# Second pass of group norm, 1x1 conv and cosine gate: the conv on four 64x64 quarters of the array

**Profile.** One profiled execution on the slowest core, in us unless ns is written; L12 is line 12 of the kernel. 1 busy time (PEld: TensorE's weight loads), 2 busy tenths in 40 slices (PEclk: granted clock), 3 DMA queues, 4 the chain that ended last, 5 costly groups with the idle time before them and its releaser, 6 DMA issues.

```text
span 2136.2 us, 58158 instructions
## 1 busy us (share of the span) xinstructions
PE 1919.1 (90%) x23628; PEld 1161.6 (54%) x23628; DVE 1893.8 (89%) x1920; ACT 875.8 (41%) x1467; POOL 620.1 (29%) x733
## 2 busy tenths in 40 slices
PE   5777777777778889999999999999999999999997
PEld 5676766766777534444444444444444444444443
DVE  6787877878788599999999999999999999999998
ACT  0110100101101255555555555555555555555554
POOL 6666756667566111111111111111111111111100
PEclk9999999999999899999999999999999999999999
DMA  9999999999999399999999999999999999999985
GB/s 373 398 393 392 399 376 387 383 389 396 376 388 362 133 333 375 337 387 380 391 384 382 389 382 392 378 386 383 380 386 394 384 381 386 384 380 389 383 341 216
DMA packets 209145, 791.99 MB, mean 371 GB/s; under 512 B 16256, under 2 KB 16256, under 8 KB 208896
## 3 DMA queue, kind: packets, MB, share of 16 engines
q0 software_dynamic: 134400, 503.36, 63.5%
q1 hardware_dynamic: 74624, 286.77, 33.1%
HBM read 521.63 MB, written 268.44 MB: 370 GB/s over the span
## 4 chain that ended last, share of the span: by engine, by line
PE 48%; DVE 20%; DMA 15%; issue 10%; POOL 5%; ACT 2%; DVEq 1%; ACTq 0%; POOLq 0%
PE banks L561 26%; PE banks L574 10%; DMA tiles_in<-in_x,run_of_row 10%; DVE turned_or_y L962 7%; PE banks L593 7%; DVE turned_or_y L748 6%; DVE piece_x L968 5%; DMA turned_or_y<-in_x,run_of_row 4%; PE banks L408 4%; POOL tiles_in L346 4%; ACT turned_or_y L702 2%; POOL turned_or_y L346 1%; DVE turned_or_y L946 1%; PE banks L472 1%; DVE turned_or_y L939 1%
## 5 line engine op out<-in xcount | busy, mean ns | idle before, releaser
L561 PE MATMUL banks<-piece_x,conv_w 128*128 128x512 f32 x2024 | 967.2, 600 | 0.9 <-ACT turned_or_y L702 0.9
L702 ACT ACTIVATE turned_or_y<-banks,conv_b 128x512 f32<-128x512 f32 x1024 | 704.0, 688 | 501.7 <-PE banks L561 488.7
L408 PE MATMUL banks<-turned_or_y 128*64 128x65 f32 x15360 | 522.0, 228 | 172.5 <-DVE turned_or_y L748 130.3
L962 DVE TENSOR_TENSOR turned_or_y<-turned_or_y,banks 128x1024 f32<-128x1024 f32 x512 | 614.5, 1211 | 55.0 <-ACT turned_or_y L702 54.8
L968 DVE TENSOR_TENSOR piece_x<-turned_or_y,piece_x 128x1024 f32<-128x1024 f32 x506 | 610.4, 1217 | 0.0
L408 PEld LDWEIGHTS banks<-turned_or_y 128*64 128x64 f32 x15360 | 489.3, 142 | 209.6 <-DVE turned_or_y L748 142.6
L748 DVE STREAM_TRANSPOSE turned_or_y<-tiles_in 128x2048 f32<-128x2048 f32 x180 | 415.2, 2309 | 127.5 <-DMA tiles_in<-in_x,run_of_row 74.2
L364 POOL DMA_DIRECT2D piece_x<-in_x x237 | 166.4, 702 | 1180.2 <-DMA out<-piece_x 1143.3
L561 PEld LDWEIGHTS banks<-piece_x,conv_w 128*128 128x128 f32 x2024 | 343.6, 190 | 299.4 <-issue 176.0
L346 POOL DMA_INDIRECT tiles_in<-in_x,run_of_row x360 | 337.4, 937 | 198.0 <-DVE turned_or_y L748 133.1
L593 PEld LDWEIGHTS banks<-turned_or_y,grams_or_select 128*128 128x128 f16 x2048 | 194.5, 98 | 346.4 <-issue 247.9
(11 more groups left out here) (106 smaller groups left out, 283.2 us busy)
## 6 DMA issues: line engine op xcount, KB each, us to landing
out<-piece_x SPq DMA_DIRECT2D x253, 1024.0 KB, 9.1
piece_x<-in_x POOLq DMA_DIRECT2D x237, 1024.0 KB, 9.7
piece_x<-in_x SPq DMA_DIRECT2D x8, 2048.0 KB, 14.9
tiles_in<-in_x,run_of_row POOLq DMA_INDIRECT x360
tiles_in<-in_x POOLq DMA_DIRECT2D x3, 1024.0 KB, 8.5
out<-tiles_in SPq DMA_DIRECT2D x3, 1024.0 KB, 8.3
turned_or_y<-in_x,run_of_row POOLq DMA_INDIRECT x120
grams_or_select<-in_select SPq DMA_DIRECT2D x1, 1024.0 KB, 9.4
```

The source lines that it names most:

```text
L408: done = nc.tensor.matmul(gram_ps[h][d * C:(d + 1) * C, :], block[:, 0:C], block, start=first and j == 0, stop=last and j == BLOCKS // 2 - ...
L561: nc.tensor.matmul(y_ps[k], conv_w[:, p, :], x_of(i, u, p)[:, k * BANK:(k + 1) * BANK], start=True, stop=True).then_inc(conv_done, 1)
L702: nc.scalar.activation(y_sb[:, n % Y_SLOTS, k * BANK:(k + 1) * BANK], y_ps[k], ACT.Identity, bias=conv_b[:, p:p + 1], scale=1.0).then_inc( ...
L962: tt(y_sb[:, n % Y_SLOTS, :], y_sb[:, n % Y_SLOTS, :], gate_ps[n % 2], ALU.mult).then_inc(gated, 1)
```

**Timings so far.**

- time, median of 3: 2139.61 us (2137.49 to 2141.33)
- the profiled execution, its time: 2137.92 us
- its span: 2136.2 us
- PE busy: 1919.1 us (90%)
- DVE busy: 1893.8 us (89%)
- ACT busy: 875.8 us (41%)
- POOL busy: 620.1 us (29%)
- moved by DMA: 791.99 MB, mean 371 GB/s
- chain that ended last: PE 48%, DVE 20%, DMA 15%, issue 10%

**Reference program.**

```python
def cosine_attention(x):
    f = x.reshape(B, C, H * W)
    colsum = f.sum(axis=2)
    score = jnp.einsum('bcn,bc->bn', f, colsum)
    norm = jnp.maximum(jnp.linalg.norm(score, axis=1, keepdims=True), EPS)
    return (score / norm).reshape(B, H, W)
xn = group_norm(x, groups=32)                       # pairs of channels
s = cosine_attention(xn)
y = jnp.einsum('bchw,oc->bohw', xn, pw_w) + pw_b[None, :, None, None]
s_ = cosine_attention(y)
raise_sp = jax.nn.softmax(s_ - s, axis=0)           # over the 16 images
att_score = jax.nn.sigmoid(s_ * (1.0 + raise_sp))[:, None, :, :]
return x + y * att_score
```

**Patch.** In `conv`, the first 512 pixels of a pair (the straight half) are computed by two matmuls of 64x64, each image's block to its own partitions in bank 5. The second 512 (the crossed half) are computed by two more, each image's block to the other image's partitions, in bank 6 or 0 by turns. ScalarE moves the straight half with one activation of 128 partitions and the crossed half with two of 64 partitions, back to the right partitions, with a bias whose halves are swapped. A fourth of the gate's spreading now waits for the straight half of the same pair. The scores of the next piece follow pairs 0, 1 and 2 (three, three and two pairs of images) instead of 0 and 1 (four and four), and the small steps on ScalarE and VectorE follow one pair later. `resident` rows of the first part move from bank 0 to bank 1.

```diff
--- before.py
+++ after.py
@@ -65,6 +65,7 @@
     BANK = 512
     HALVES = PIECE // BANK
     Y_SLOTS = 4
+    Y_OUTS = 3
     STORE_PAIRS = 2
     STORES = PAIRS // STORE_PAIRS
     OWN_SLOTS = IN_SLOTS - 1
@@ -72,9 +73,9 @@
     EXTRA_GROUPS = EXTRA_PAIRS // STORE_PAIRS
     assert EXTRA_GROUPS * STORE_PAIRS == EXTRA_PAIRS < PAIRS
 
-    SCORES_AFTER = {0: range(0, 4), 1: range(4, 8)}
-    ROWS_AFTER, EXP_AFTER, TANH_AFTER = 1, 4, 6
-    TURN_AFTER, SOFTMAX_AFTER, GATE_AFTER = 1, 3, 5
+    SCORES_AFTER = {0: range(0, 3), 1: range(3, 6), 2: range(6, 8)}
+    ROWS_AFTER, EXP_AFTER, TANH_AFTER = 2, 5, 7
+    TURN_AFTER, SOFTMAX_AFTER, GATE_AFTER = 2, 4, 6
 
     PAIRS_OF = {"early": (0, PAIRS - 2), "late": (PAIRS - 2, PAIRS)}
     EARLY_Y = 2
@@ -156,6 +157,7 @@
         conv_in = sb("conv_in", [P, 2, PAIRS])
         cy = sb("cy", [P, PAIRS])
         conv_b = sb("conv_b", [P, PAIRS])
+        conv_b_swapped = sb("conv_b_swapped", [P, PAIRS])
         sw = sb("sw", [P, 2, PAIRS])
         parts = sb("parts", [P, 6, PAIRS])
         totals = sb("totals", [P, 6, PAIRS])
@@ -224,7 +226,8 @@
         resident_ps = [banks[:, 2 + r // 2, r % 2 * PART:(r % 2 + 1) * PART] for r in range(SLOTS)]
         unused_ps = banks[:, 6:8, :].rearrange("q a n -> q (a n)")
         unused_rows_ps = banks[:, 1, 0:PART]
-        y_ps = [banks[:, 5 + k, :] for k in range(HALVES)]
+        straight_ps = banks[:, 5, :]
+        crossed_ps = [banks[:, b, :] for b in (6, 0)]
         gate_ps = [banks[:, 1 + 2 * g:3 + 2 * g, :].rearrange("q a n -> q (a n)") for g in range(2)]
 
 
@@ -245,6 +248,7 @@
         tile_gathered = [sem(f"tile_gathered{i}") for i in range(IN_SLOTS)]
         resident_summed = sem("resident_summed")
         resident_out = sem("resident_out")
+        bias_swapped = sem("bias_swapped")
         resident_squared = sem("resident_squared")
         scores_turned = sem("scores_turned")
         scores_summed = sem("scores_summed")
@@ -548,18 +552,26 @@
 
             late_scores(3)
             pe.wait_ge(resident_squared, SLOTS)
-            nc.tensor.matmul(banks[:, 0, 0:SLOTS], same_score, resident_norm[:, :],
+            nc.tensor.matmul(banks[:, 1, 0:SLOTS], same_score, resident_norm[:, :],
                              start=True, stop=True).then_inc(pe_coef, 1)
 
 
             def conv(i, u, p):
 
                 n = u * PAIRS + p
+                if isinstance(i, int) and i == 0 and n < EARLY_Y:
+                    at_least(pe, y_ready, (n - 1) * Y_OUTS + 1)
                 for k in range(HALVES):
-
-                    at_least(pe, y_ready, i * (SLOTS * PAIRS * HALVES) + (n - 1) * HALVES + k + 1)
-                    nc.tensor.matmul(y_ps[k], conv_w[:, p, :], x_of(i, u, p)[:, k * BANK:(k + 1) * BANK],
-                                     start=True, stop=True).then_inc(conv_done, 1)
+                    pixels = slice(k * BANK, (k + 1) * BANK)
+                    for h in range(2):
+                        rows = slice(h * C, (h + 1) * C)
+                        if k == 0:
+                            sums = straight_ps[rows, :]
+                        else:
+                            sums = crossed_ps[n % 2][(1 - h) * C:(2 - h) * C, :]
+                        last = nc.tensor.matmul(sums, conv_w[rows, p, rows], x_of(i, u, p)[rows, pixels],
+                                                start=True, stop=True)
+                    last.then_inc(conv_done, 1)
 
             def sum_scores(i, u, pairs):
 
@@ -590,6 +602,9 @@
 
                         at_least(pe, gated, i * (SLOTS * PAIRS) + n - 1)
                         for j in range(QUADS):
+                            if j == QUADS - 1:
+
+                                at_least(pe, y_ready, i * (SLOTS * PAIRS * Y_OUTS) + n * Y_OUTS + 1)
                             last = nc.tensor.matmul(gate_ps[n % 2][:, j * PART:(j + 1) * PART], select[:, j, p, :],
                                                     gate_rows[:, u % 2, :], start=True, stop=True)
                         last.then_inc(gate_spread, 1)
@@ -654,6 +669,10 @@
             sum_resident(PAIRS - 1)
             keep_gram(B - 1)
             conv_weights("late")
+            act.wait_ge(dve_coef, dve_at["conv_b_late"])
+            for h in range(2):
+                nc.scalar.copy(conv_b_swapped[h * C:(h + 1) * C, :],
+                               conv_b[(1 - h) * C:(2 - h) * C, :]).then_inc(bias_swapped, 1)
             for r in range(SLOTS):
 
                 act.wait_ge(scores_summed, r + 1)
@@ -699,8 +718,15 @@
 
 
                 at_least(act, conv_done, i * (SLOTS * PAIRS * HALVES) + n * HALVES + k + 1)
-                nc.scalar.activation(y_sb[:, n % Y_SLOTS, k * BANK:(k + 1) * BANK], y_ps[k], ACT.Identity,
-                                     bias=conv_b[:, p:p + 1], scale=1.0).then_inc(y_ready, 1)
+                at = slice(k * BANK, (k + 1) * BANK)
+                if k == 0:
+                    nc.scalar.activation(y_sb[:, n % Y_SLOTS, at], straight_ps, ACT.Identity,
+                                         bias=conv_b[:, p:p + 1], scale=1.0).then_inc(y_ready, 1)
+                    return
+                for h in range(2):
+                    rows, lanes = slice(h * C, (h + 1) * C), slice((1 - h) * C, (2 - h) * C)
+                    nc.scalar.activation(y_sb[rows, n % Y_SLOTS, at], crossed_ps[n % 2][lanes, :], ACT.Identity,
+                                         bias=conv_b_swapped[lanes, p:p + 1], scale=1.0).then_inc(y_ready, 1)
 
             def pieces(i, last_pieces):
                 for u in range(SLOTS):
@@ -726,6 +752,7 @@
             act.wait_ge(tile_summed, TILES)
             act.wait_ge(dve_coef, dve_at["row_b"])
             score_rows_out(0)
+            act.wait_ge(bias_swapped, 2)
             y_out(0, 0, 0, 0)
             exponentials(0)
             y_out(0, 0, 0, 1)
@@ -900,7 +927,7 @@
             step("row_k", nc.vector.tensor_copy(row_k[:, :], banks[:, 4, 1:2]))
 
             dve.wait_ge(pe_coef, pe_at["resident"])
-            step("row_resident", nc.vector.tensor_reduce(row_resident[:, :], banks[:, 0, 0:SLOTS], AX_X, ALU.add))
+            step("row_resident", nc.vector.tensor_reduce(row_resident[:, :], banks[:, 1, 0:SLOTS], AX_X, ALU.add))
             step("row_norm2", tt(row_norm2[:, :], row_resident[:, :], banks[:, 4, 0:1], ALU.add))
             step("row_held", ts(row_norm2[:, :], row_norm2[:, :], NORM_EPS ** 2, None, ALU.max))
             dve.wait_ge(act_coef, act_at["row_norm"])
@@ -957,7 +984,7 @@
                     def gate(p):
                         n = u * PAIRS + p
 
-                        at_least(dve, y_ready, i * (SLOTS * PAIRS * HALVES) + (n + 1) * HALVES)
+                        at_least(dve, y_ready, (i * (SLOTS * PAIRS) + n + 1) * Y_OUTS)
                         at_least(dve, gate_spread, i * (SLOTS * PAIRS) + n + 1)
                         tt(y_sb[:, n % Y_SLOTS, :], y_sb[:, n % Y_SLOTS, :], gate_ps[n % 2], ALU.mult).then_inc(gated, 1)
```

**Predicted.** The prediction took VectorE to bound the second pass, at about 21.3 us per piece. Saving 0.5 us on 61 pieces, about 30 us, less 1 us for the swapped bias, gave 2110 us, 2085 to 2175 in 8 of 10 cases.

**Effect.** Slower: a run takes 6.2% more time than it did.

| | before | after |
|---|---|---|
| time, median | 2138.84 us (2137.49 to 2141.33) | 2271.51 us (2268.37 to 2272.89) |
| ratio | | 1.0617, 95% interval 1.06 to 1.0633 |
| span of the profiled execution | 2136.2 us | 2269.4 us |
| PE busy | 1919.1 us | 1712.0 us |
| ACT busy | 875.8 us | 1223.8 us |

A forecast was written before the change was run, and what follows sets the result against it.

The forecast's parts named there:

- VectorE then keeps 20.7 us plus gaps and small stalls at exp and tanh, about 21.3 us per piece: Second pass: VectorE's 20.7 us busy per piece stays, and with gaps and small stalls a piece takes about 21.3 us.
- the chain of the kernel before: Second pass before the change: from one TensorE instruction to the next, conv, gate spreading and score lumps, 21.0 us per piece.
- A conv was to fall from 1.72 us to about 0.9: Conv of each pair in the second pass: if four quarters overlap as score strips do, about 0.9 us.
- TensorE's load was to fall to 14.5 us per piece: TensorE in the second pass: with the shorter conv, from 21.0 to about 14.5 us per piece.
- It should stay just under VectorE: ScalarE with three activations per pair: 18.0 us per piece plus idle time around score lumps, just under VectorE.
- The named way to a slower kernel: Quarters of different rows writing one bank go one after the other: about 22.3 us per piece, 2170 us; slower overall 0.28.
- the 394 GB/s that the forecast needed: Transfers in the second pass, at 385 GB/s, would have to reach 394; expected to hold, as loads are issued pieces ahead.

**Why the prediction was wrong.**

Forecast were 2110 us, a gain of 30; measured are 2271.51 us against 2138.84, a loss of 133.

**Main cause: the next piece's gate is handed over one pair later.** While a piece is worked on, TensorE sums the scores of the next piece in lumps, and small steps on ScalarE and VectorE (rows, exp, softmax, tanh, gate by row) make its gate from them; the last one, a transpose on VectorE, hands the gate over to TensorE, which spreads it over the channels. The change moved these steps one pair down, to make room for a third lump. In the changed kernel TensorE then waits 2.7 us per piece for VectorE's hand-over (124.2 us in 46 pieces). Scores, conv and activations of the next pairs come behind that spreading in program order, so VectorE waits 2.7 us per piece for the conv's output, where it waited 0.9 before. Undoing it shows it: with exp, softmax, tanh and gate by row put back one pair and the rest of the change kept, the kernel took 2164.17 us, 107 us less. It costs even without quarters: the kernel before with the new order alone took 2225.0 us, ratio 1.0398. Of the other 25 us, about 11 are the third lump (with two lumps and the whole old order the quarters took 2153.6 us) and about 15 the quarters with their third activation (2153.6 less 2138.84).

**The step that failed** is "VectorE then keeps 20.7 us plus gaps and small stalls at exp and tanh, about 21.3 us per piece". Measured were 23.85 us per piece. The prediction added up the load of each engine and took the largest, and looked at the moved steps only for the stalls that they meet themselves. It did not ask who waits for their last product. In the kernel before it is ready just in time (start us, us; L949 hands the gate over, L593 spreads it):

```profile
1496.81 0.45 DVE L949 STREAM_TRANSPOSE turned_or_y<-turned_or_y 128x256 f16<-128x256 f16 x1
...
1498.41 0.61 PE L593 MATMUL banks<-turned_or_y,grams_or_select 128*128 128x256 f16 x4 [0.26 <-DVE turned_or_y L962]
```

The gate was handed over at 1497.26 and the spreading began at 1498.41, behind the multiplication of pair 6: 1.15 us to spare, and a pair takes 2.7. The prediction also took the chain of the kernel before to go from one TensorE instruction to the next. TensorE's instructions are only 69% of that chain between 1400 and 2000 us; once per piece it goes through VectorE's steps of the gate and the multiplication of pair 6 to the spreading, the very place that the change moved.

**A faster engine made the wait longer.** With the full-array conv and the new order TensorE reached the late gate 1.38 us early, with quarters 2.75 us early. That much of TensorE's relief went there.

**The clock was left out.** The prediction had TensorE's clock as a given. In the changed kernel TensorE is idle for 2.5 to 3.0 us ahead of the gate, and in 23 of the 46 pieces between 900 and 2000 us, every other one, it is slow behind that. In the one looked at closely the granted clock was 0.50 (1.2 of the 2.4 GHz): the spreading took 1.03 us instead of 0.61, and 24 records of scores 2.48 us instead of 1.50. Such a piece was 1.40 us longer, which makes about 43 us in all. The Trainium skill (TensorE: Matmul & The Clock Gate, "What's actually happening") says that the throttled state is the default and activity releases it. The trace agrees in so far as the low clock stands behind the idle time; in the other 23 pieces 2.5 to 2.8 us of idle time left the spreading at full speed, and why is open. Ten useless matmuls in the wait brought the clock to 1.00 and the kernel to 2229.17 us, 42 us less. So about a third of the loss is clock, caused by the same late gate and contained in its 107 us.

**The conv itself got faster as forecast, by a little less.** A conv was to fall from 1.72 us to about 0.9; it takes 1.03. TensorE's load was to fall to 14.5 us per piece; with quarters in the old order it is busy 17.5 us in a 22 us piece. The conv is about 1 us of that difference (8 x 0.13). Most of the rest is the spreading, cut in two by the wait for the straight half: convs start 2.13 us apart there (1502.30 and 1504.43), of which 1.03 are conv and 0.39 idle time, so a spreading costs 0.7 us instead of 0.44.

**ScalarE's third activation cost more than its load.** "It should stay just under VectorE" holds for ScalarE's load: forecast were 18.0 us per piece, and with quarters in the old order it is busy 17.7 (884.09 us for 400 pairs). It does not hold for its place in the ring. With the third activation alone, on the full-array conv, the kernel took 2281.2 us (ratio 1.0667), because the single bank of the second half came free too late for the next conv. With quarters and the old order it took 2153.6 us (ratio 1.0069). There the two shorter convs between the multiplication of pair 6 and that of pair 2 save 1.76 us, and two additions take it back: 0.60 us of waiting for the straight half in the middle, and 1.3 us more of activations at the end. Only the first of the two was tested: moving the wait for the straight half behind the lump brought 17 us, to 2136.65 us, no different from the kernel before. In that kernel VectorE is busy 20.8 us of a piece of 21.7, so the 0.6 us forecast for gaps and stalls came out at 0.9 even there.

**The named way to a slower kernel was another one.** It was that quarters of different rows writing one bank would go one after the other, 1.72 us per conv. They don't: 1.03 us. No other way to a slower kernel was priced in the range's upper end, 2175 us, and the measured time lies 96.5 us above it.

**The transfers** were not what held the changed kernel: it moved 352 GB/s in a stretch where the kernel before moved 385. Whether they would carry the 394 GB/s that the forecast needed is open: no run got above 387 GB/s over such a stretch (with the order put back and the wait moved), and the DMA share of the kernel before is 1.01 already.

**What to carry to other kernels.**

When a diff moves a step in program order, find its consumer in the chain and ask how early the product arrives now; slack at the step itself says nothing. Where engines hand work around a ring, add up the ring (matmul, activation, the fourth matmul behind it, lump, matmul) beside the loads of the engines: here no engine was over 88% busy and the kernel was 6% slower. A relief of one engine is worth only what the next wait lets through; if that wait leaves TensorE idle, look at the granted clock behind it.

**What the runs showed of the hardware.**

- Four 64x64 fp32 quarters ran side by side: eight records of 512 columns take 1.03 us in the chain (a full-array conv, four records of 512 columns, takes 1.72), though the two quarters of a half, of different rows of the array, both write one bank (bank 5 for the straight half), each to its own 64 partitions. The Trainium skill (TensorEngine Tiling (Array Packing), "Gotcha 1: PSUM Pressure") says that different row tiles cannot access the same PSUM bank at the same time. By that rule the quarters of a half would go one after the other, and a conv would stay near 1.72 us (an estimate). No such cost is seen, so here separate partitions of the bank were enough.
- An activation of 64 partitions and 512 elements takes 682 ns, one of 128 partitions 683 ns: half the partitions save nothing. The Trainium skill (ScalarE: Activation LUTs, "Rules for kernel authors") budgets about 0.3 us per instruction and about 0.83 ns per element; an estimate from it, 0.3 + 512 x 0.83 ns, is 0.72 us, a little over what the trace has.
- The same idle time of 2.75 us was followed by the lower clock in one piece (granted clock 0.50, lump 2.48 us) and by a lump at full speed in the next (1.50 us), by turns through 46 pieces.
